# Attention's second run with probabilities as the stationary operand

## The chip, the cores and the metric

The kernel runs on one core of one Trainium2 chip. TensorE does the matrix products; VectorE, ScalarE and GpSimd do the elementwise work; SyncE issues most transfers. TensorE runs at one of two clocks, 1.2 or 2.4 GHz, and the profile shows which one was granted as a share of the higher. The metric is device microseconds of one execution, the median over the runs. Before the change it is 2724.8 us (three runs, 2724.73 to 2725.94).

## The reference, cut to what matters

The program is a small two-layer network: attention, a mixture of experts, an RWKV-like block, Mamba, and a second set of such blocks. The change touches the attention block alone, 8 sequences of 512 tokens, 16 heads of 64:

```python
q, k = _head_rmsnorm(q, q_gamma), _head_rmsnorm(k, k_gamma)
sim = jnp.einsum('bhid,bhjd->bhij', q, k)
sim = jnp.tanh(sim / SOFTCLAMP) * SOFTCLAMP      # 50
sim = sim * DIM_HEAD ** (-0.5)
attn = jax.nn.softmax(sim, axis=-1)
out = jnp.einsum('bhij,bhjd->bhid', attn, v)
out = out.transpose(0, 2, 1, 3).reshape(b, n, HEADS * DIM_HEAD)
return out @ Wo
```

All of it is in float32. The clamp bounds the exponent, so no maximum is subtracted, and the softmax is an exponential, a sum over the keys and a division.

## The kernel before, in words

Attention has two runs. `project_heads` computes q, k and v for all tokens, norms q and k per head, and stores them to a DRAM tensor `qkv`. `attend`, the second run, which the change rewrites, goes over 8 sequences (here: batches) of 8 pairs of heads, 64 pairs in all; the first and the last batch are written out, and the six between are one hardware loop. Tokens are cut into 4 tiles of 128 (`GT`). Each engine runs its own list of instructions in the order of the code (functions `batch`, with `use_at` placing odd jobs in slots), and semaphores link them.

For a pair, TensorE turns q and k (`turn_pair`, 8 transposes of 128x128, L1176), VectorE scales them and splits each into a float32r part and a remainder (L1055 to L1063), and TensorE forms the scores with keys on the partitions (`scores`, 24 float32r products of 512 columns, two heads side by side in the two halves of the array, L1184). ScalarE applies tanh and exp (L1146, L1151) into `pr`. In `values` (L1196) v is the stationary operand, 128x64, and the probabilities move through it 512 columns at a time: 16 float32 products a pair, whose result has the head's dimension on the partitions. The trace records each float32 product as two matmuls and two weight loads ("records" below).

Division: GpSimd adds the four key tiles of `pr` (L1125, L1129). In the slots of `use`, TensorE sums over the partitions with columns of ones ("sums", L1209), VectorE takes reciprocals of 128x512 (L1077), TensorE spreads them over the partitions ("spread", L1213), and VectorE multiplies (L1082). The last product ("out", L1217) is 8 float32 products of 256 columns for each of 4 token tiles of a batch, added to `x_all` (L1085). After the last pair, "out" and what is left of the spreads runs by itself (`epilogue`).

Loads: one DMA a pair brings q, k and v, 768 KB in pieces of 1536 B, into one of four buffers.

## Time and profile before

| | |
|---|---|
| median of three runs | 2724.8 us |
| the profiled execution | 2724.11 us |
| its span (first to last instruction) | 2722.4 us |
| TensorE (PE) busy | 2221.4 us, 82% |
| VectorE (DVE) busy | 1470.1 us, 54% |
| ScalarE (ACT) busy | 1192.6 us, 44% |
| GpSimd (POOL) busy | 1148.1 us, 42% |
| attention's second run, from its first transfer's issue | 752.1 to 1511.7 us |

The profile is of one execution. Busy times are unions of an engine's instructions; the span is what they all lie in, and the execution's own time is 1.7 us longer than its span. A share over the whole span mixes stages with different limits, so the stretch of the second run is read by itself. "PE" are matmuls, whose ends are modelled, and "PEld" weight loads, which lie beside them; what a group of matmuls costs is read from start to start of the groups and not from the durations, which overlap.

### The profile page before, as it was taken

How to read it: one execution, taken by the hardware profiler on the slowest of the kernel's cores; microseconds unless marked ns; L12 is line 12 of the kernel's file. 1: busy time of each engine (PE TensorE's matmuls, PEld its weight loads, DVE VectorE, ACT ScalarE, POOL GpSimd, SP SyncE). 2: the span in 40 equal slices, each digit the busy share in tenths (PEclk: the TensorE clock that was granted, in tenths of full speed). 3: DMA queues.
4: the chain of work that ended last, by engine and by line, in shares of the span. 5: the costliest groups of instructions: out<-in, count | busy, mean ns of one | idle time of the engine just before them, and what ended most of it. 6: DMA issues, size and time to landing. Idle time of an engine off the chain costs nothing. (4 is left out here: it accounts for less than half of the span.)

```text
span 2722.4 us, 50377 instructions
## 1 busy us (share of the span) xinstructions
PE 2221.4 (82%) x15500; PEld 1545.4 (57%) x15500; DVE 1470.1 (54%) x2269; ACT 1192.6 (44%) x1396; POOL 1148.1 (42%) x712
## 2 busy tenths in 40 slices
PE   4079994999879999999998508999587953999978
PEld 1079993777634555455544307998364531666646
DVE  4933334776634444443453593333584568666667
ACT  2022223666567666766673102222123433666622
POOL 2034443777757656765663103444001112444400
PEclk9589996999989999999998858999798975999989
DMA  4859944666632222222220456994301100000001
GB/s 154 328 165 300 300 110 129 200 201 188 190 124 82 71 77 69 89 67 76 69 89 8 150 217 192 303 299 85 106 31 56 58 31 23 24 31 31 24 28 46
DMA packets 246786, 328.35 MB, mean 121 GB/s; under 512 B 12577, under 2 KB 213665, under 8 KB 234017
## 3 DMA queue, kind: packets, MB, share of 16 engines
q1 hardware_dynamic: 228256, 301.93, 33.8%
q0 software_dynamic: 18432, 25.18, 4.9%
q8 instruction: 55, 0.90, 0.1%
q14 instruction: 43, 0.34, 0.0%
HBM read 230.60 MB, written 100.66 MB: 122 GB/s over the span
## 5 line engine op out<-in xcount | busy, mean ns | idle before, releaser
L1129 POOL TENSOR_TENSOR attn_total<-attn_total,attn_pr 128x1024 f32<-128x1024 f32 x128 | 303.9, 2374 | 206.1 <-ACT attn_pr L1151 198.0
L1146 ACT ACTIVATE attn_pr<-attn_pS 128x1024 f32<-128x1024 f32 x256 | 248.1, 1021 | 224.9 <-PE attn_pS L1184 224.9
L1151 ACT ACTIVATE attn_pr<-attn_pr 128x2048 f32<-128x2048 f32 x128 | 244.8, 1912 | 9.8
L1196 PE MATMUL attn_pO<-attn_pr,attn_qkv 128*64 128x512 f32 x1024 | 248.0, 605 | 1.3 <-ACT attn_pr L1151 1.3
L869 POOL TENSOR_TENSOR heads_rn<-heads_ss,const_minus_half 128x16 f32<-128x16 f32 x64 | 207.0, 3248 | 78.0 <-DVE heads_ss L825 77.3
L631 PE MATMUL moe_b_pH<-moe_b_xgT,moe_b_w 128*128 128x128 f32 x1536 | 185.7, 280 | 0.0
L631 PE MATMUL moe_a_pH<-moe_a_xgT,moe_a_w 128*128 128x128 f32 x1536 | 185.1, 280 | 0.0
L631 PEld LDWEIGHTS moe_b_pH<-moe_b_xgT,moe_b_w 128*128 128x128 f32 x1536 | 176.9, 194 | 7.9 <-issue 7.9
L631 PEld LDWEIGHTS moe_a_pH<-moe_a_xgT,moe_a_w 128*128 128x128 f32 x1536 | 176.3, 193 | 7.9 <-issue 7.9
L1125 POOL TENSOR_TENSOR attn_total<-attn_pr 128x1024 f32<-128x1024 f32 x64 | 152.3, 2380 | 60.9 <-ACT attn_pr L1151 56.4
L938 PE MATMUL heads_pc<-heads_w,heads_xT 128*128 128x512 f32 x384 | 153.3, 399 | 8.7 <-DVE heads_xT_lo L818 8.7
L938 PE MATMUL heads_pc<-heads_w,heads_xT_lo 128*128 128x512 f32 x384 | 153.7, 400 | 0.0
L938 PE MATMUL heads_pc<-heads_w_lo,heads_xT 128*128 128x512 f32 x384 | 153.1, 399 | 0.0
L882 ACT ACTIVATE heads_qkv<-heads_pc 128x512 f32<-128x512 f32 x192 | 113.5, 591 | 84.9 <-PE heads_pc L938 84.9
L702 DVE TENSOR_TENSOR moe_b_hb<-moe_b_pH,moe_b_b 128x1024 f32<-128x1024 f32 x48 | 58.8, 1225 | 163.9 <-PE moe_b_pH L631 163.9
L702 DVE TENSOR_TENSOR moe_a_hb<-moe_a_pH,moe_a_b 128x1024 f32<-128x1024 f32 x48 | 58.8, 1225 | 163.1 <-PE moe_a_pH L631 163.1
L1196 PEld LDWEIGHTS attn_pO<-attn_pr,attn_qkv 128*64 128x64 f32 x1024 | 62.1, 136 | 121.2 <-issue 116.4
L1072 DVE COPY attn_raw<-attn_pO 128x512 f32<-128x512 f32 x64 | 44.3, 692 | 151.6 <-PE attn_pO L1196 147.5
L1184 PE MATMUL attn_pS<-attn_qT,attn_kT 64*128 64x512 f32 x512 | 115.5, 447 | 10.5 <-DVE attn_spread L1111 10.5
L1217 PE MATMUL attn_px<-attn_wo,attn_o 128*128 128x256 f32 x512 | 121.9, 393 | 2.3 <-DVE all_x L1085 1.5
L1217 PEld LDWEIGHTS attn_px<-attn_wo,attn_o 128*128 128x128 f32 x512 | 96.8, 194 | 40.1 <-issue 22.7
L829 DVE TENSOR_TENSOR heads_qkv<-heads_qkv,heads_rn 128x1024 f32<-128x1024 f32 x64 | 78.4, 1226 | 74.3 <-POOL heads_rn L869 74.3
(411 smaller groups left out, 4823.0 us busy)
## 6 DMA issues: line engine op xcount, KB each, us to landing
moe_a_w<-in_w SPq DMA_DIRECT2D x48, 1024.0 KB, 6.1
qkv<-heads_qkv SPq DMA_DIRECT2D x96, 512.0 KB, 3.3
attn_qkv<-qkv SPq DMA_DIRECT2D x64, 768.0 KB, 4.4
moe_b_w<-in_w SPq DMA_DIRECT2D x48, 1024.0 KB, 6.1
moe_a_w<-in_w SPq DMA_DIRECT2D x48, 256.0 KB, 8.8
moe_b_w<-in_w SPq DMA_DIRECT2D x48, 256.0 KB, 8.8
all_x<-x SPq DMA_DIRECT2D x16, 512.0 KB, 5.9
gz<-mamba_proj_gz SPq DMA_DIRECT2D x32, 256.0 KB, 2.0
```

The costliest lines, as they stand in the source:

```text
L631: last = pe.matmul(pH[:, v, j, :], w1[:, u, c, j * P:(j + 1) * P], xgT[:, v, c, :], start=(c == 0), stop=(c == KC - 1))
L702: dve.tensor_tensor(hb[:, u % 2], pH[:, u % 2], bias, ALU.add).then_inc(h_biased, 1)
L869: pool.tensor_tensor(rn[:, t, a], ss[:, t, a], const.minus_half[:, 0:HEADS], ALU.pow).then_inc(rn_ready, 1)
L882: act.activation(qkv[:, t, j // 2, heads, :], pc[:, j, :].rearrange("p (h d) -> p h d", d=DH), ACT.Copy).then_inc(chunk_kept, 1)
L938: last = pe.matmul(pc[:, j, :], x[:, c, tokens], by[:, c, columns], start=(c == 0 and m == 0), stop=(c == KC - 1 and m == 2))
L1125: pool.tensor_tensor(total[:, p], pr[:, b, :, 0, :], pr[:, b, :, 1, :], ALU.add).then_inc(added, 1)
L1129: pool.tensor_tensor(total[:, p], total[:, p], pr[:, b, :, j, :], ALU.add).then_inc(added, 1)
L1146: act.activation(pr[:, p % 2, :, j, :], pS[:, j % 2], ACT.Tanh).then_inc(tanh_ready, 1)
L1151: act.activation(keys, keys, ACT.Exp, scale=CLAMP * DH ** -0.5).then_inc(exp_ready, 1)
L1184: last = pe.matmul(pS[:, j % 2, v, :], keys[rows, p % 2, j * P:(j + 1) * P], queries[rows, p % 2, :], start=(k == 0), stop=(k == 2))
L1196: last = pe.matmul(pO[rows, :], qkv[:, p % 4, j, 2, rows], pr[:, p % 2, v, j, :], start=(j == 0), stop=(j == GT - 1))
L1217: last = pe.matmul(px[:, 0:D], o[:, p, tokens], wo[:, p, :], start=(p == 0), stop=(p == PAIRS - 1))
```

## The change

The products of `values` are turned round: a 128x128 block of the probabilities is stationary and v moves, 64 columns of it and one column of ones, so that the sum over the keys comes out as column 65. Tokens are then on the partitions, and the division is by a reciprocal of 128x4 and one multiplication per head (`divide`). TensorE turns the quotients (`turn_back`, 4 transposes a pair), VectorE splits them into a float32r part and a remainder (`keep`), and `last_product` has three float32r products in place of each float32 one. It runs in halves of 4 pairs, one a step. GpSimd's additions, the "sums" and the "spread" are gone. q and k are no longer turned by TensorE: a pair's q and k come in by four DMAs of 32 partitions each in pieces of 128 B, block by block, and VectorE turns the 32x32 blocks (`dve.transpose`); v comes by two DMAs in pieces of 256 B. `qkv` in DRAM is laid out with q, k and v apart. The output weights are split into two float32r parts once, at the start.

```diff
-                            sp.dma_start(qkv_dram[bass.ds(n, 1), :, t * P:(t + 1) * P, a, :].rearrange("n q p d -> p (n q) d"),
+                            sp.dma_start(qkv_dram[bass.ds(n, 1), :, a, t * P:(t + 1) * P, :].rearrange("n q p d -> p (n q) d"),
...
-                def load(n, p):
-                    sp.dma_start(qkv[:, p % 4].rearrange("p t a d -> p t (a d)"),
-                                 qkv_dram[bass.ds(n, 1), p].rearrange("n (t p) a d -> p (n t) (a d)", p=P)
-                                 ).then_inc(qkv_landed[p % 4], 16)
+                def load_qk(n, p):
+                    for c in range(4):
+                        rows = slice(32 * c, 32 * c + 32)
+                        sp.dma_start(qk[rows, p % 4].rearrange("i a (b j) -> i (a b) j", j=32),
+                                     qkv_dram[bass.ds(n, 1), p, 0:2, :, rows].rearrange("n a (b i) j -> i (n a b) j", i=32)
+                                     ).then_inc(qk_landed[p % 4], 16)
+
+                def load_v(n, p):
+                    for v in range(2):
+                        at = (DH + 1) * v
+                        sp.dma_start(vs[:, p % 4, :, at:at + DH],
+                                     qkv_dram[bass.ds(n, 1), p, 2, :, DH * v:DH * v + DH].rearrange("n (t p) d -> p (n t) d", p=P)
+                                     ).then_inc(v_landed[p % 4], 16)
...
+                    dve.transpose(flat[:, 0, :], qk[:, p % 4, 0, :]).then_inc(q_turned, 1)
+                    dve.transpose(flat[:, 1, :], qk[:, p % 4, 1, :]).then_inc(k_turned, 1)
...
+                def divide(n, p, v):
...
+                    dve.reciprocal(rec[:, v, :], both[:, :, 0 if v else DH]).then_inc(rec_ready, 1)
+                    dve.tensor_tensor(o[:, p % 2, :, DH * v:DH * v + DH], both[:, :, v:DH + v],
+                                      rec[:, v, :].unsqueeze(2).to_broadcast([P, GT, DH]), ALU.mult).then_inc(normed, 1)
+                def keep(n, p):
...
+                    dve.tensor_copy(oT[:, p, :], pT[:]).then_inc(oT_high, 1)
+                    dve.tensor_tensor(oT_lo[:, p, :], pT[:], oT[:, p, :].bitcast(F32), ALU.subtract).then_inc(oT_ready, 1)
...
-                wait_at(act, pv_ready, m + 1, ready)
-                wait_at(act, added, 3 * m + 3, ready)
+                if not (fixed(m) and m < 2):
+                    wait_at(act, value_psum[1], m - 1, ready)
...
-                    for j in range(2 * a, 2 * a + 2):
-                        for v in range(2):
-                            rows = slice(DH * v, DH * v + DH)
-                            last = pe.matmul(pO[rows, :], qkv[:, p % 4, j, 2, rows], pr[:, p % 2, v, j, :],
-                                             start=(j == 0), stop=(j == GT - 1))
+                    for t in range(GT):
+                        for j in range(GT):
+                            last = pe.matmul(pO[:, v, t * (DH + 1):(t + 1) * (DH + 1)], pr[:, p % 2, v, j, t * P:(t + 1) * P],
+                                             vs[:, p % 4, j, DH * v:DH * v + DH + 1], start=(j == 0), stop=(j == GT - 1))
...
-                        for p in range(PAIRS):
-                            last = pe.matmul(px[:, 0:D], o[:, p, tokens], wo[:, p, :], start=(p == 0), stop=(p == PAIRS - 1))
+                    for q in range(4 * half, 4 * half + 4):
+                        for k, (x, by) in enumerate(((oT, wo), (oT, wo_lo), (oT_lo, wo))):
+                            last = pe.matmul(px[:, 0:D], x[:, q, tokens], by[:, q, :], start=(q == 4 * half and k == 0),
+                                             stop=(q == 4 * half + 3 and k == 2))
```

How the order moves is seen on two engines. First TensorE in the loop over the batches, before: the end of one pair and the start of the next (`attn_pS` are scores, `attn_pO` is the product with v, `attn_turned` the turned q and k; L32 rows are waits).

```order
L1184 MATMUL attn_pS<-attn_qT,attn_kT_lo 128x512 x2
L32 ISA
L1196 MATMUL attn_pO<-attn_pr,attn_qkv 64x512 x4
L1176 MATMUL attn_turned<-const_ident,attn_qkv 128x128 x8
L32 ISA
L1184 MATMUL attn_pS<-attn_qT,attn_kT 128x512 x2
L1184 MATMUL attn_pS<-attn_qT_lo,attn_kT 128x512 x2
L1184 MATMUL attn_pS<-attn_qT,attn_kT_lo 128x512 x2
```

The same place after the change (`attn_pT` are the turned quotients, `attn_px` is the last product):

```order
L1183 MATMUL attn_pS<-attn_qT,attn_kT_lo 128x512 x2
L32 ISA x3
L1195 MATMUL attn_pO<-attn_vs,attn_pr 128x65 x16
L1205 MATMUL attn_pT<-const_ident,attn_o 128x128 x4
L32 ISA
L1183 MATMUL attn_pS<-attn_qT,attn_kT 128x512 x2
```

Twice a pair, 4 products of 512 columns with 64 stationary columns became 16 of 65 columns with 128 stationary ones; between the scores' halves stand 4 transposes where 8 stood.

Then VectorE in the same loop, before: a pair whose slots hold one "spread".

```order
L1072 COPY attn_raw<-attn_pO 128x512
L1055 TENSOR_SCALAR attn_qT<-attn_turned,attn_scale 128x512
L1057 CAST attn_kT<-attn_turned 128x512
L32 ISA
L1059 SCALAR_TENSOR_TENSOR attn_qT_lo<-attn_turned,attn_scale,attn_qT 128x512
L32 ISA
L1063 TENSOR_TENSOR attn_kT_lo<-attn_turned,attn_kT 128x512
```

And one step after the change (`attn_flat` is a pair's q and k turned by VectorE):

```order
L1106 TENSOR_TENSOR all_x<-all_x,attn_px 128x256
L32 ISA x3
L1067 STREAM_TRANSPOSE attn_flat<-attn_qk 128x512
L1068 STREAM_TRANSPOSE attn_flat<-attn_qk 128x512
L32 ISA
L1070 TENSOR_SCALAR attn_qT<-attn_flat,attn_scale 128x512
L1072 CAST attn_kT<-attn_flat 128x512
```

```order
L1078 TENSOR_TENSOR attn_kT_lo<-attn_flat,attn_kT 128x512
L32 ISA x2
L1090 RECIPROCAL attn_rec<-attn_pO 128x4
L32 ISA
L1092 TENSOR_TENSOR attn_o<-attn_pO,attn_rec 128x4x64
L1098 CAST attn_oT<-attn_pT 128x512
L1100 TENSOR_TENSOR attn_oT_lo<-attn_pT,attn_oT 128x512
```

VectorE's list has gained the transposes, the divisions and the splitting of the quotients, and each step has an addition to `x_all`; the large reciprocals and the copies of `attn_raw` are gone.

## Rows read from the trace of the kernel before

**Rows 1.** By stretch: length, PE, PEld, DVE, ACT, POOL busy, clock, DMA share, GB/s.

```profile
971.77:1062.17 90.40, 89.44 (x499) 46.99 (x497) 39.55 (x54) 61.63 (x49) 56.85 (x25) 1.00 0.24 75
1466.10:1511.70 45.60, 34.98 (x112) 18.09 (x110) 10.55 (x13) 3.27 (x3) 5.89 (x3) 0.81 0.00 1
```

**Rows 2.** Waits in that batch: waiter, awaited, us in total, times, longest.

```profile
ACT attn_pr L1146 <- PE attn_pS L1184: 27.3, 16, 4.0
```

**Rows 3.** Timeline of TensorE: start us, duration us, engine, line, operation.

```profile
971.77 3.72 PE L1217 MATMUL attn_px<-attn_wo,attn_o 128*128 128x256 f32 x16
975.33 1.04 PE L1176 MATMUL attn_turned<-const_ident,attn_qkv 128*128 128x128 f32 x8
...
1000.08 1.94 PE L1196 MATMUL attn_pO<-attn_pr,attn_qkv 128*64 128x512 f32 x8
1001.95 1.09 PE L1176 MATMUL attn_turned<-const_ident,attn_qkv 128*128 128x128 f32 x8
1002.98 0.50 PE L1184 MATMUL attn_pS<-attn_qT,attn_kT 64*128 64x512 f32 x2
...
1004.57 1.94 PE L1196 MATMUL attn_pO<-attn_pr,attn_qkv 128*64 128x512 f32 x8
...
1062.17 3.72 PE L1217 MATMUL attn_px<-attn_wo,attn_o 128*128 128x256 f32 x16
```

**Rows 4.** Timeline of weight loads in Mamba's projection, L1633 moving 32 columns.

```profile
2121.50 0.55 PEld L1633 LDWEIGHTS mamba_proj_pbc<-mamba_proj_theta_w,mamba_proj_xT 128*128 128x128 f32 x4
2121.97 0.30 PEld L1620 LDWEIGHTS mamba_proj_pxz<-mamba_proj_w,mamba_proj_xi 128*128 128x128 f32 x2
```

**Rows 5.** Timeline of TensorE in the second mixture of experts.

```profile
1799.07 3.84 PE L631 MATMUL moe_b_pH<-moe_b_xgT,moe_b_w 128*128 128x128 f32 x32
1802.74 0.38 PE L621 MATMUL moe_b_pT<-const_ident,moe_b_xg 128*128 128x128 f32 x2
```

**Rows 6.** Timeline of TensorE in the first run, float32r products.

```profile
600.07 0.39 PE L938 MATMUL heads_pc<-heads_w,heads_xT 128*128 128x512 f32 x1
...
602.40 0.40 PE L938 MATMUL heads_pc<-heads_w_lo,heads_xT 128*128 128x512 f32 x1
```

**Rows 7.** Groups by line and form in that batch: busy us, mean ns of one.

```profile
L1151 ACT ACTIVATE attn_pr<-attn_pr 128x2048 f32<-128x2048 f32 x17 | 32.5, 1912 | 1.6
L1146 ACT ACTIVATE attn_pr<-attn_pS 128x1024 f32<-128x1024 f32 x32 | 31.0, 1022 | 27.3 <-PE attn_pS L1184 27.3
L1077 DVE RECIPROCAL attn_rec<-attn_px 128x512 f32<-128x512 f32 x2 | 6.7, 3358 | 6.1 <-PE attn_px L1209 6.1
L1055 DVE TENSOR_SCALAR attn_qT<-attn_turned,attn_scale 128x512 fp32r<-128x512 f32 x8 | 6.0, 744 | 0.0
L1057 DVE CAST attn_kT<-attn_turned 128x512 fp32r<-128x512 f32 x8 | 5.4, 681 | 0.0
L1085 DVE TENSOR_TENSOR all_x<-all_x,attn_px 128x256 f32 x4 | 1.7, 421 | 16.2 <-PE attn_px L1217 16.2
```

**Rows 8.** DMA queue totals of two stretches, 1516.0:1518.5 and 500:530: packets, MB, share.

```profile
q1 hardware_dynamic: 272, 0.05, 11.3%
q1 hardware_dynamic: 10591, 5.42, 61.2%
```

**Rows 9.** Timeline of the second run's start.

```profile
752.07 2.40 SPq L1023 DMA_DIRECT2D attn_qkv<-qkv  x4
...
764.85 0.17 DVE L1103 TENSOR_SCALAR attn_gamma<-attn_gamma 128x16 f32<-128x16 f32 x1 [18.83 <-DMA attn_wo<-in_wo]
...
768.89 0.79 PE L1184 MATMUL attn_pS<-attn_qT,attn_kT 64*128 64x512 f32 x2 [10.50 <-DVE attn_spread L1111]
...
777.96 1.91 ACT L1151 ACTIVATE attn_pr<-attn_pr 128x2048 f32<-128x2048 f32 x1
```

**Rows 10.** Timeline of the second run's end: last scores, last addition.

```profile
1465.78 0.40 PE L1184 MATMUL attn_pS<-attn_qT,attn_kT_lo 64*128 64x512 f32 x2
...
1511.27 0.42 DVE L1085 TENSOR_TENSOR all_x<-all_x,attn_px 128x256 f32<-128x256 f32 x1 [3.81 <-PE attn_px L1217]
```

More of the change, by code:

```diff
@@ L982, in attend, with fixed, back, last_tile @@
         score_ready, tanh_ready, exp_ready = s.sem("score_ready"), s.sem("tanh_ready"), s.sem("exp_ready")
[L983 to L984 removed]
+        value_psum = s.sems("value_psum", 2)
+        rec_ready, normed = s.sem("rec_ready"), s.sem("normed")
+        o_psum, oT_high, oT_ready = s.sem("o_psum"), s.sem("oT_high"), s.sem("oT_ready")
+        px_psum, px_free = s.sem("px_psum"), s.sem("px_free")
         stored = s.sem("stored")
[L987 to L1007 removed]
+        LAST = PAIRS * BATCH
+        def fixed(m):
+            return isinstance(m, int)
+        def back(n, p, k):
+            return (n, p - k) if p >= k else (n - 1, p - k + PAIRS)
+        def last_tile(n, p):
+            if p >= 6:
+                return n, 0, p - 6
+            return (n - 1, 0, p + 2) if p < 2 else (n - 1, 1, p - 2)
         def over_batches(eng, batch):
@@ L1074, in use @@
[L1074 to L1085 removed]
+                    wait_at(dve, value_psum[v], m + 1, ready)
@@ new lines, in step @@
+                def step(n, p):
+                    m = PAIRS * n + p
+                    if not (fixed(m) and m < 2):
+                        divide(*back(n, p, 2), 1)
+                    if not (fixed(m) and m < 7):
+                        add(*back(n, p, 1))
+                    if not (fixed(m) and m >= LAST - 1):
+                        turn_pair(*((n, p + 1) if p + 1 < PAIRS else (n + 1, 0)))
+                    if not (fixed(m) and (m < 1 or m > LAST)):
+                        divide(*back(n, p, 1), 0)
+                    if not (fixed(m) and m < 2):
+                        keep(*back(n, p, 2))
@@ L1097, in batch @@
-                        if here:
-                            use(*here)
-                dve.sem_inc(pv_ready, 2)
+                        step(n, p)
                 dve.sem_inc(px_free, 1)
-                dve.wait_ge(landed, 32)
+                dve.wait_ge(landed, 16)
                 dve.tensor_scalar(gamma[:], gamma[:], 1.0, None, ALU.add).then_inc(setup, 1)
@@ L1167, in _ @@
             def _(pe):
-                def turn_pair(n, p):
-                    m = PAIRS * n + p
-                    if not (isinstance(n, int) and m == 0):
-                        wait_at(pe, q_free, m, ready)
-                        wait_at(pe, k_free, m, ready)
-                    wait_at(pe, qkv_landed[p % 4], 32 * n + (16 * (p // 4) + 16), ready)
-                    for a, count in enumerate((q_turned, k_turned)):
-                        for t in range(GT):
-                            last = pe.transpose(turned[:, a, t * P:(t + 1) * P], qkv[:, p % 4, t, a, :], const.ident[:])
-                        last.then_inc(count, 1)
                 def scores(m, p, j):
@@ L1201, in use @@
-                def use(what, n, which, number):
-                    wait_at(pe, px_free, number + 1, ready)
-                    if what == "sums":
-                        wait_at(pe, added, 3 * PAIRS * n + (12 * which + 18), ready)
-                        for c in range(2):
-                            for p in range(4 * which + 2 * c, 4 * which + 2 * c + 2):
-                                for v in range(2):
-                                    rows = slice(row(p, v) // 32 * 32, row(p, v) // 32 * 32 + 32)
-                                    last = pe.matmul(px[rows, :], column[:, c, :], total[:, p, v, :], start=(c == 0), stop=(c == 1),
-                                                     skip_group_check=True)
-                    elif what == "spread":
-                        wait_at(pe, rec_ready, 2 * n + (which // 4 + 1), ready)
-                        last = pe.matmul(px[:], spread[:, which % 4].rearrange("p v d -> p (v d)"), rec[:], start=True, stop=True)
-                    else:
-                        tokens = slice(which * P, (which + 1) * P)
-                        for p in range(PAIRS):
-                            last = pe.matmul(px[:, 0:D], o[:, p, tokens], wo[:, p, :], start=(p == 0), stop=(p == PAIRS - 1))
@@ L1218, in use, with step @@
                     last.then_inc(px_psum, 1)
-                def batch(n):
-                    for p in range(PAIRS):
-                        m = PAIRS * n + p
+                def step(n, p):
+                    m = PAIRS * n + p
+                    scored = not (fixed(m) and m >= LAST)
+                    if scored:
                         wait_at(pe, q_free, m + 1, ready)
```

234 lines of the change are left out of this document (111 added, 123 removed).

## The prediction

> **What bounds the kernel now.** I read the page first for the stages, then the busy time by stretch, the waits, TensorE's timeline, and last the groups by form for prices. The second run of attention is one stretch of 760 us. In a batch in its middle TensorE is busy 89.44 of 90.40 us at the full clock (1.00, that is 2.4 GHz), while VectorE has 39.55, ScalarE 61.63 and GpSimd 56.85 [rows 1]. ScalarE waited 27.3 us for scores, 16 times [rows 2]: it stands behind TensorE, not before it. So the run is bound by the sum of what TensorE is given. What the change takes from GpSimd and saves in waits of ScalarE is worth nothing here; a batch costs what TensorE's list costs. The batch's length is the distance of two equal groups, 971.77 to 1062.17 = 90.40 us [rows 3], 11.30 a pair.
>
> **TensorE's list for a pair after the change.** Durations overlap, so each price is from start to start.
>
> Scores stay: one half is 1002.98 to 1004.57 = 1.59 us [rows 3], two are 3.18.
>
> The product with v is the big term. Before, half a pair's was 1000.08 to 1001.95 = 1.87 us, 3.74 a pair [rows 3]. Now it is 32 float32 products, 64 records, each with 128 stationary columns and only 65 moving. Moving them is cheap: a record of 256 columns took about 0.223 us (16 of them from 971.77 to the next group at 975.33, 3.56 us [rows 3]), 0.87 ns a column, so 65 columns are 0.057 us. But each record needs its own block of the probabilities loaded. The case with little to move is 32 columns: four loads began at 2121.50 and the next group's at 2121.97, 0.117 us a load [rows 4]. With 128 columns moving, 32 records took 3.67 us, 0.115 each [rows 5]. The pace is the same though four times as much is moved, so it is the load that sets it, and the move lies beside it. I take 0.116: 64 x 0.116 = 7.42 us. Bounds: 0.111, half of that 0.223, which is 128 columns moving with the load wholly hidden, and 0.120, the spacing inside the four loads of rows 4 ((0.55 - 0.19)/3, 0.19 being one load).
>
> The Trainium skill speaks against this change here. "TensorE: Matmul & The Clock Gate", section "LDWEIGHTS (loading the stationary operand)", has a load cost its columns divided by 1.2 in ns, whatever the contraction, which is 107 ns for 128 columns. Rows 4 are 9% above that. By the page's figure the product with v would be 6.83 us a pair and the forecast below would be 2766; by the rows it is 7.42 and 2803.
>
> Turning the quotients: 4 transposes. Eight took 1001.95 to 1002.98 = 1.03 [rows 3]; so 0.51.
>
> Last product: 4 x 3 = 12 float32r records of 256 columns a step. The nearest rows are float32r with 128 stationary and 512 moving columns, ten of them from 600.07 to 602.40, 0.233 us each [rows 6]. 512 columns in the clock granted would be 0.213, so 0.020 is added; for 256 columns I take 0.107 + 0.020 = 0.127, 1.52 us a step. Bounds: 0.117 (half the row) and 0.233 (the whole, if the price did not fall with the columns). It replaces "out", 4 x 3.56 a batch or 1.8 a pair.
>
> Gone from TensorE are the 8 transposes (1.0), "spread" and "sums" and "out". Sum: 3.18 + 7.42 + 0.51 + 1.52 = 12.63 us a pair, 101.0 a batch, against 90.4. The product with v alone costs 3.7 more, and all that is removed gives back 2.4.
>
> **Do the others keep up?** ScalarE: two 1.94 pairs of tanh and two exps of 1.91 [rows 7], 7.7 us of 12.6; its only wait beside the scores is for values two pairs back. VectorE a step: 4 operations of q and k (0.744 x 2 + 0.681 x 2 = 2.85), the two of `keep` (1.36), two multiplications of 128x256 and the addition (0.421 x 3 = 1.26), two small reciprocals (0.17 each, as the smallest instruction of rows 9: 0.34), 5.8 in all, and two 32x32 transposes of 128x512, which the trace does not show. They lie between 0.55 (an element a cycle a little under the 0.68 of the cast) and 3.36 (the slowest VectorE operation of that size [rows 7]). I take 0.7, the cast's: 7.2 us. At 3.36 it would be 12.5 and just under the step. The order on VectorE puts the division that TensorE's next values wait for first in the step, 6.8 us ahead of its use, so its latency is covered; queued behind it are the addition (waits for the last product) and the turning for the next pair, which has until the step's end.
>
> Loads: 4096 pieces of 128 B and 1024 of 256 B a pair, 320 for each of 16 engines, where 512 pieces of 1536 B were. The price by piece: a load in 192 B pieces moved 272 packets in 11.3% of 2.5 us x 16, 16.6 ns each; the stores of 512 B pieces 61.2% of 30 us x 16 over 10591 = 27.7 ns [rows 8]. So 320 x 16.6 = 5.3 us, at most 8.9, of 12.6. Four buffers are filled in turn; SyncE issues q and k after VectorE has turned the buffer's last pair but waits for the values of that pair before v, and the next pair's q and k queue behind: still over two steps (25 us) ahead. The six issues cost 2.2 to 3.6 us (0.6 each [rows 9]), hidden. The rearranged stores of the first run are the same bytes in the same pieces: nothing, at most 2 us either way, since TensorE bounds that run too.
>
> **The two ends.** Start: VectorE waited for the output weights until 764.85, and the scores began at 768.89 [rows 9]. Now it waits for gamma alone, behind four loads of q and k (4096 packets, 4.2 us): about 759.5, plus 3.1 of the old 4.0 and 1.4 of transposes, 764.0. The first batch has no values in its first step, no turning in two, no last product in six: 7.4 + 1.0 + 9.1 = 17.5 off. It has stalls: the first values need both exps, 11.0 us after the first score (777.96 + 1.91 - 768.89 [rows 9]) where the list gets there in 4.8, so 6.2; VectorE then stands before the splitting of the weights (landed near 779 after 20480 packets and 1 MB, 5.4 us of work) while the pair after next waits for it, some 6 (0 to 16); and the low clock at first, 1.6. Together +13.8. End: before, 45.6 us from the last scores [rows 1, 10], with TensorE idle for 10.6 of them. Now what follows the last scores is, in order, a half value (3.7), a last product (1.5), two half values with a turning between (7.9), a last product (1.5), a turning (0.5) and five last products, each with its addition before the next may start (5 x 2.1): 25.6, and 1.4 for a lower clock at the end: 27. ScalarE's last exps (3.9 us) are done within the first two of these.
>
> **The sum.** 8 x 101.0 = 808; less 17.5, plus 13.8, less 5.2 (half a pair's values and the last product of the last step, counted in the end) = 799 to the last scores; plus 27 = 826. From 764.0 that ends at 1590, where the kernel before ended at 1511.7: +78. The profiled execution took 2724.11, its span and 1.7 around it, and 2802 would be its counterpart; the median of the runs is 0.7 above it: 2803.
>
> **Rivals.**
> *Loads hidden, moving columns alone count (faster).* Then a record is 0.057 us, 3.65 a pair, and the pair 8.86, still above ScalarE's 7.7. By the same sum: 8 x 70.9 - 13.8 + 13.8 - 3.3 + 20 = 584, ending at 1348: 164 us less, 2561. For it: weight loads do lie beside matmuls all over the trace. Against it: rows 4, where almost nothing moves and the pace stays at 0.117. Of the sum, a record must cost under 0.097 us for the change to win (78 us over 64 x 63 records = 0.019). The page named above, section "Back-to-back issue gap", has an isolated warm matmul cost its columns over 2.4 plus 2.5 ns; by that rule alone the records would be near this rival's price. Rows 4 and 5 go against it.
> *Load and move one after the other (slower still).* A record is 0.116 + 0.057 = 0.173: +0.057 x 4030 = +230, 3033. Against: in rows 5, 128 columns (0.111 us to move) and a load fit in 0.115.
> *The small pieces bound it (slower still).* It decides from 12.61/320 = 39 ns a packet. At 60 ns, twice the 512 B price, a pair costs 19.2 us: +6.6 x 60, near 3200. For: pieces of 128 B appear nowhere in the trace, and each DMA writes only 32 partitions. Against: 16.6 ns for 192 B.
> *VectorE bounds it:* only with transposes over 3.4 us; then a few tens of us more, at the edge of the range.
>
> **Chances.** Forecast 0.80; slower still by serial loads 0.04, by pieces 0.05, by VectorE 0.03; loads hidden 0.05; in between near the balance 0.03. What a measurement of this kernel can tell from no change is about 0.2%, 5 us. Faster 0.06, same 0.02, slower 0.92. The range: the load at 0.111 to 0.120 gives -20 to +16; the last product at 0.117 to 0.233 gives -8 to +82, of which I take half; the ends -8 to +12. That is 2767 to 2872; I go to 2755 below, since no row shows a load with nothing beside it.
>
> **What would show it.** In the profile after: values' records start 0.115 to 0.12 apart with weight loads back to back; TensorE busy 99% in a batch of 101 us; last product's twelve within 1.5 us; ScalarE waiting for scores some 5 us a pair; DMA share near 0.4; VectorE's transposes under 1 us; first scores at about 764; about 27 us from the last scores to the last addition. Wrong would be a batch under 90 us (loads hidden), TensorE waiting for VectorE's turned q, or loads landing just before use.

## The result

The kernel changed takes 2835.4 us (median of four executions, 2831.8 to 2844.0) against 2724.8: ratio 1.041, interval 1.039 to 1.043. The forecast was 2803. Measured again later beside other kernels it took 2816.2 (six executions, 2801 to 2861): 1.032, interval 1.030 to 1.035. An execution over 1.5% above the fastest of its kernel (2861 here, 2829 of the kernel with the loop written out) counts in the medians and ranges below, but in no ratio. Both ratios stand; why they differ is part of what follows. The executions go by the mean clock that TensorE was granted (as a share of 2.4 GHz): 2801.3 us at 0.913, 2820.3 at 0.906, 2834.9 at 0.902, 2844.0 at 0.900.

Where the 110.8 us of the profiled execution (2834.9 against 2724.11) are: the second run of attention lasts from 752.94 to 1617.93 us, 865.0, where it lasted 759.6 before (752.07 to 1511.69 [rows 9, 10]); that is +105.4. It starts 0.9 us later, and what follows it is 4.4 us longer.

One pass of the loop and the end, by stretch (length, PE, PEld, DVE, ACT, POOL busy, clock, DMA share, GB/s); they answer to [rows 1]:

```profile
1089.70:1192.00 102.30, 100.26 (x834) 89.42 (x834) 49.64 (x105) 61.59 (x48) 0.00 (x0) 1.00 0.38 69
1591.88:1617.93 26.05, 23.00 (x190) 21.89 (x188) 7.48 (x18) 3.27 (x3) 0.00 (x0) 1.00 0.00 1
```

TensorE is busy 100.3 of 102.3 us at the full clock: still the bound, with a longer list (834 records where there were 499). GpSimd has nothing left, VectorE is at half, the DMA share is 0.38.

TensorE's timeline of one pair in it, against [rows 3]:

```profile
1102.23 0.50 PE L1183 MATMUL attn_pS<-attn_qT,attn_kT 64*128 64x512 f32 x2
...
1103.81 3.79 PE L1195 MATMUL attn_pO<-attn_vs,attn_pr 128*128 128x65 f32 x32
1107.43 0.60 PE L1205 MATMUL attn_pT<-const_ident,attn_o 128*128 128x128 f32 x4
1107.97 0.50 PE L1183 MATMUL attn_pS<-attn_qT,attn_kT 64*128 64x512 f32 x2
...
1109.55 3.79 PE L1195 MATMUL attn_pO<-attn_vs,attn_pr 128*128 128x65 f32 x32
1113.15 0.36 PE L1217 MATMUL attn_px<-attn_wo,attn_oT 128*128 128x256 f32 x1
...
1114.75 0.50 PE L1183 MATMUL attn_pS<-attn_qT,attn_kT 64*128 64x512 f32 x2
```

A pair is 1102.23 to 1114.75 = 12.52 us. Read from start to start: two halves of scores 3.16, two halves of values 3.62 + 3.60 (64 records at 0.113), turning 0.54, last product 1.60.

What lies beside it: ScalarE's waits in that pass ([rows 2] before), and VectorE's groups (busy, mean ns), against [rows 7]:

```profile
ACT attn_pr L1156 <- PE attn_pS L1183: 39.2, 16, 4.9
```

```profile
L1067 DVE STREAM_TRANSPOSE attn_flat<-attn_qk 128x512 f32<-128x512 f32 x8 | 5.7, 712 | 2.7 <-PE attn_pS L1183 1.4 <-issue 1.3
L1070 DVE TENSOR_SCALAR attn_qT<-attn_flat,attn_scale 128x512 fp32r<-128x512 f32 x8 | 3.6, 445 | 0.0
```

The 32x32 transposes cost 0.71 and 0.67 us, and scaling q costs 0.445 where it was 0.744 from PSUM [rows 7].

Two things are new. First, TensorE's clock in the first batch (length, PE busy, clock, DMA share, GB/s; kernel changed, profiled execution of the first measurement):

```profile
770.00:790.00 20.00, 19.68 (x90) 0.52 0.42 97
790.00:810.00 20.00, 20.00 (x92) 0.50 0.23 40
810.00:830.00 20.00, 20.00 (x91) 0.50 0.23 40
830.00:850.00 20.00, 20.00 (x107) 0.60 0.23 41
850.00:870.00 20.00, 20.00 (x171) 1.00 0.45 79
```

From about 771 to 846 us TensorE is busy but for 0.3 us and has 1.2 GHz granted; a half's values there take 7.09 us. From the first scores at 761.77 to 872.42 (seven pairs' scores, six steps of values, five turnings, one last product) are 110.65 us; the same list at 2.4 GHz, by the prices above, is 69.7 us. Of the excess of 40.9, waits are 2.9 and the clock 38.0.

This low clock is not the one of the start. After 20.5 us without work, 2.4 GHz was back before 768, some five us after the first scores, as in the kernel before, where it was back at about 774. Then TensorE waited 2.58 us for ScalarE, and behind this wait the clock fell (stretches, then the first scores behind the wait, then the same place in the kernel before):

```profile
766.00:768.00 2.00, 1.46 (x8) 0.67 0.95 189
768.00:770.00 2.00, 0.00 (x0) 1.00 1.17 184
770.00:772.00 2.00, 1.97 (x12) 0.69 1.15 207
```

```profile
770.03 0.50 PE L1183 MATMUL attn_pS<-attn_qT,attn_kT 64*128 64x512 f32 x2 [2.58 <-ACT attn_pr L1156]
```

```profile
771.75 1.97 PE L1176 MATMUL attn_turned<-const_ident,attn_qkv 128*128 128x128 f32 x8
...
776.16 1.94 PE L1196 MATMUL attn_pO<-attn_pr,attn_qkv 128*64 128x512 f32 x8 [0.67 <-ACT attn_pr L1151]
```

The kernel before had eight transposes and then the first pair's values to do there, and TensorE waited at most 0.67 us; 2.4 GHz stayed. The change took the transposes away and put the first values a step later. So the second pair's scores come at once, and they wait until ScalarE, busy with its first exp, has applied tanh to the first pair's last scores.

Second, TensorE idle where a pass of the loop begins. Its timeline, the last record of one pass and the first of the next, and the branch in the queue of its weight loads (min/median/max ns, first and last start), first of the kernel changed, then of the kernel before:

```profile
984.92 0.28 PE L1217 MATMUL attn_px<-attn_wo,attn_oT_lo 128*128 128x256 f32 x1
...
987.41 0.50 PE L1183 MATMUL attn_pS<-attn_qT,attn_kT 64*128 64x512 f32 x2 [2.21 <-issue]
...
L1247 PEldq COMPARE_BRANCH  x6: 83/3374/3542, 983.0 to 1494.8; - x6
```

```profile
L1011 PEldq COMPARE_BRANCH  x6: 83/215/215, 924.5 to 1376.3; - x6
```

The branch back took 3.4 us where it took 0.2, and TensorE stood idle 2.0 to 2.2 us five times, 10.4 in all, waiting for nothing that the profile shows. The distance of the branches gives the mean pass of any of these kernels: (1494.8 - 983.0) / 5 = 102.36 us here, 90.36 before.

### The profile page after: what moved, and what is told of

It is laid out like the page before. It is cut to its first block and busy times, and to the rows that moved or that the text cites. A ratio compares the mean times of both kernels' runs of the same rounds, so it can differ in the third digit from the quotient of the medians.

```text
span 2833.0 us, 57415 instructions
## 1 busy us (share of the span) xinstructions
PE 2340.2 (83%) x18188; PEld 1913.7 (68%) x18188; DVE 1551.4 (55%) x2663; ACT 1193.5 (42%) x1396; POOL 693.2 (24%) x518
## 5 line engine op out<-in xcount | busy, mean ns | idle before, releaser
L1195 PEld LDWEIGHTS attn_pO<-attn_vs,attn_pr 128*128 128x128 f32 x4096 | 490.3, 200 | 48.0 <-issue 47.0
L1195 PE MATMUL attn_pO<-attn_vs,attn_pr 128*128 128x65 f32 x4096 | 508.1, 284 | 0.3 <-ACT attn_pr L1161 0.3
L1090 DVE RECIPROCAL attn_rec<-attn_pO 128x4 f32<-128x4 f32 x128 | 23.3, 182 | 371.5 <-PE attn_pO L1195 286.5
L1183 PE MATMUL attn_pS<-attn_qT,attn_kT 64*128 64x512 f32 x512 | 119.7, 463 | 33.5 <-DVE attn_kT_lo L1078 20.5
L1183 PE MATMUL attn_pS<-attn_qT_lo,attn_kT 64*128 64x512 f32 x512 | 106.1, 409 | 0.0
L1183 PE MATMUL attn_pS<-attn_qT,attn_kT_lo 64*128 64x512 f32 x512 | 105.6, 406 | 0.0
L1183 PEld LDWEIGHTS attn_pS<-attn_qT,attn_kT 64*128 64x128 f32 x512 | 50.5, 192 | 61.0 <-issue 46.3
```

The source lines that it names most:

```text
L1090: dve.reciprocal(rec[:, v, :], both[:, :, 0 if v else DH]).then_inc(rec_ready, 1)
L1183: last = pe.matmul(pS[:, j % 2, v, :], keys[rows, p % 2, j * P:(j + 1) * P], queries[rows, p % 2, :], start=(k == 0), stop=(k == 2))
L1195: last = pe.matmul(pO[:, v, t * (DH + 1):(t + 1) * (DH + 1)], pr[:, p % 2, v, j, t * P:(t + 1) * P], vs[:, p % 4, j, DH * v:DH * v + DH + ...
```

## The experiments

Theories after the result. T1: a record of the values costs the load of its 128 columns. T2: the surplus over the forecast is the low clock in the first batch, not waits. T3: the branch over the longer body costs TensorE 2 us a pass. T4: the parts that are not the turned product (q and k by VectorE, float32r in the last product) are gains that could be had with v stationary.

| kernel | median us | range | ratio to before | mean pass |
|---|---|---|---|---|
| changed, first / second measurement | 2835.4 / 2816.2 | 2832-2844 / 2801-2861 | 1.041 / 1.032 | 102.36 / 104.16 |
| 128 columns moved | 2807.7 | 2805-2812 | 1.031 | 103.56 |
| loop written out | 2796.9 | 2786-2829 | 1.025 | |
| six products more a step | 2819.8 | 2818-2826 | 1.036 | 102.46 |
| last product float32 | 2839.5 | 2824-2858 | 1.044 | 104.20 |
| 70 products ahead | 2809.3 | 2804-2814 | 1.032 | 102.62 |
| values float32r | 2580.2 | 2580-2608 | 0.951 | 71.84 |
| values float32r, written out, 70 ahead | 2573.5 | 2568-2589 | 0.945 | |
| before, VectorE turns q, k | 2712.6 | 2708-2714 | 0.996 | 88.28 |
| the same, turning first | 2808.6 | 2806-2813 | 1.032 | 102.38 |
| the same as the first, last product float32r | 2915.7 | 2911-2921 | 1.071 | 114.40 |
| before, values float32r | 2634.8 | 2633-2636 | 0.967 | 78.62 |

(The 95% intervals of the ratios reach at most 0.005 to either side; each ratio is to the kernel before measured beside it, 2722.5 to 2724.8.)

**More columns moved (T1).**

```diff
-pe.matmul(pO[:, v, t*(DH+1):(t+1)*(DH+1)], pr[...], vs[:, p % 4, j, DH*v:DH*v + DH + 1], ...)
+pe.matmul(pO[:, v, t*P:(t+1)*P], pr[...], vs[:, p % 4, j, v:v + P], ...)
```

> Each product with the values moves 128 columns of the v tile in place of 65; the 63 more are computed and not used, and the result is the same. If a record costs what loading its 128 stationary columns costs and the moving lies beside the next load: 128 columns take 0.111 us to move (a record of 256 took 0.223), under the 0.113 that a record takes now, so the time stays at 2835, up to +15 where the two meet so closely. If load and move add up: 63 more columns at 0.87 ns are 0.055 us, times 4096 records +225, 3060. If the moving sets the pace already (0.113 is 65 columns at 1.74 ns): 0.223 a record, +450, 3285.

Measured 2807.7. TensorE's timeline in a pair of it:

```profile
1112.23 3.84 PE L1195 MATMUL attn_pO<-attn_vs,attn_pr 128*128 128x128 f32 x32
1115.91 0.60 PE L1205 MATMUL attn_pT<-const_ident,attn_o 128*128 128x128 f32 x4
```

32 records take 3.68 and 3.59 us (1118.03 to 1121.62, the second half), 7.27 a pair against 7.22: twice the columns for 0.05 us. The move lies beside the load, and T1 stands against both rivals (+225, +450). That the whole is faster than 2835 is the clock again: the profile has 0.95 in 770:790 and 1.00 from there to 950. A third rival, a fixed price of any record whatever it loads, is out by the trace of the kernel before, in Mamba's scan:

```profile
2320.95 1.08 PE L2026 MATMUL mamba_scan_p_y<-mamba_scan_mat,mamba_scan_xw 128*32 128x128 f32 x32
2321.96 0.65 PE L2039 MATMUL mamba_scan_p_so<-mamba_scan_xe,mamba_scan_bcs 128*64 128x256 f32 x4
```

There 32 float32 records with 32 stationary columns take 1.01 us, 0.032 each. Nor is 0.113 the price of 128 stationary columns in every type: four bfloat16 records with 128 of them (48 rows, L1996) took 0.22 us there (2316.45 to 2316.67), 0.055 each.

**Values in float32r (T1 from the other side).** Probabilities and v are rounded to float32r, and nothing makes up for it.

```diff
+dve.tensor_copy(vr[:, p % 4], vs[:, p % 4])             # vr is float32r
-pe.matmul(pO[...65 columns], pr[...], vs[...], ...)
+pe.matmul(pO[...66 columns], pr[...].bitcast(F32R), vr[...], ...)
```

> The kernel changed, with the product of probabilities and v in float32r: one record a product in place of two. What is changed of the computation: probabilities and v (cast by VectorE, 0.45 us a pair) are rounded to float32r and no second product makes up for it. Theory (a record costs the load of its 128 columns, 0.113 us, whatever the type): 32 records fewer a pair, -3.6 us x 64 = -231, 2604; TensorE's list is then 8.9 us a pair, still over ScalarE's 7.7. Rival 1: the price goes with the product, not the record (a float32r load as dear as two): 2835. Rival 2: a load of float32r is cheaper still and ScalarE bounds: 7.7 a pair, 2530.

Measured 2580.2. A half of a pair's values:

```profile
1104.92 1.97 PE L1205 MATMUL attn_pO<-attn_vr,attn_pr 128*128 128x66 f32 x16
1106.73 0.66 PE L1215 MATMUL attn_pT<-const_ident,attn_o 128*128 128x128 f32 x4
```

16 records in 1.81 us: again 0.113 each, at half the number. The pair is 8.97 us (1101.74 to 1110.71). T1 forecast -231; it is -236 from the second measurement, -255 from the first. That the total comes so close is luck in part: the gap at the passes' start went as well, and a new wait of 9.6 us for VectorE's cast of v came in the first batch. The pass is the better measure: 30.5 us shorter (102.36 to 71.84), which is 8 x (12.52 - 8.97) and the gap of 2.1. And the branch in this kernel's queue takes 0.2 us again:

```profile
L1256 PEldq COMPARE_BRANCH  x6: 76/212/225, 912.6 to 1271.8; - x6
```

**The loop written out (T3).**

```diff
-with pe.Fori(1, BATCH - 1) as n:
-    batch(n)
+for n in range(1, BATCH - 1):                            # and so on every engine
+    batch(n)
```

> The six passes of the second run's loop are written out one after another on all engines, nothing else. If TensorE's idle 2.2 us at the start of each later pass (five times, the queue's branch took 3.5 us) comes from the branch back over the longer body: those go and the time falls by 8 to 11 us, 2826. If it is an ordinary wait that only fell there, or fetching code costs the same in a straight line: no change, 2835, and the idle time appears at other places.

Measured 2796.9; the kernel changed in the second measurement 2816.2. The gaps are gone: from 850 to 1550 us TensorE is busy all 700, where the kernel changed has 689.6 in the first measurement and 688.4 in the second. That is the 10 us of T3. The rest is the clock: part is luck at the start (here 2.4 GHz came back at about 801), but part belongs to the gap. In the second measurement of the kernel changed, three of the five gaps came with a stretch at 1.2 GHz (timeline and stretches of two of them):

```profile
961.66 0.80 PE L1183 MATMUL attn_pS<-attn_qT,attn_kT 64*128 64x512 f32 x2 [2.57 <-issue]
...
1168.36 0.50 PE L1183 MATMUL attn_pS<-attn_qT,attn_kT 64*128 64x512 f32 x2 [2.30 <-issue]
```

```profile
960.00:965.00 5.00, 3.34 (x15) 0.66 0.68 117
965.00:970.00 5.00, 5.00 (x45) 1.00 0.13 20
...
1170.00:1180.00 10.00, 10.00 (x48) 0.50 0.15 23
```

So a pass was 104.16 there and 102.36 in the first measurement. The branch is dear in every kernel with 802 to 834 TensorE records a pass (3.4 to 3.7 us), and cheap with 499 (before) and 578 (values in float32r): the boundary lies between. What it consists of was not tested. Code fetched again is likely: the instruction queue q8 moved 52 packets in 900:1500, but 2 in the kernel before in 900:1400 and 4 in the one with values in float32r in 880:1300; with the loop written out it moves 40 with no gap.

**The clock of the first batch (T2).** Three kernels.

```diff
+if fixed(m) and m < 6:                                   # a: in each of the first six steps
+    for k in range(6):
+        pe.matmul(px[:], kT[0:DH, p % 2, 0:P], qT[0:DH, p % 2, :], ...)
```

> In each of the first six steps TensorE is given six float32r products of 512 columns more, into the last product's PSUM bank, which nothing reads then: 36 records, 8 us of work at 2.4 GHz and 16 at 1.2. In the kernel changed, TensorE was busy 100% from 770 to 848 us with 1.2 GHz granted, and the first batch took 38 us more than its list at 2.4 GHz. If what TensorE does there (scores of 64 rows and products that each load anew, nothing else) is what keeps the clock low, 2.4 GHz is granted some steps earlier and the time falls by 10 to 30 us, 2815. If the clock comes back at its own time whatever TensorE does: the 36 records add 8 to 16 us, 2845 to 2850. If the low clock is not the reason for the 38 us: also +8.

```diff
+for k in range(70):                                      # b: ahead of the first scores
+    pe.matmul(px[:, 0:P], const.ident[:], const.ident[:], ...)
```

> The kernel changed, and ahead of its first scores TensorE is given 70 products of the identity with itself (128 columns, about 16 us at 2.4 GHz) in the time in which it waits for q and k (idle from 741 to 762). Theory: 1.2 GHz is granted in the first batch because TensorE stood idle for 20 us before it; busy, it enters the batch at 2.4 and the 38 us do not come: 2797, and the runs lie closer together than 2832 to 2844. Rival: the scores and values of the first batch bring the clock down by themselves: 2835. If the 70 products run past the landing of q and k: up to +10 on either.

c: the kernel changed again, unaltered.

> The kernel changed, unaltered, measured beside the others. Its lists of the first batch are the same as in the kernel with the loop written out (2786 to 2829 in six runs) and, but for the last product, as in the one with the float32 last product (2824 to 2858). If the moment at which 2.4 GHz is granted again in the first batch differs from execution to execution: five runs spread over some 20 to 40 us, 2800 to 2850, and the granted clock of each goes with its time. If it is fixed by the kernel: 2832 to 2844 again.

Measured 2819.8, 2809.3 and 2816.2. c settles that the moment differs from execution to execution: five of the six lie in 2801 to 2827, a spread of 26 us where 20 to 40 was expected, with the granted clock in step; its profile (2820.3) has 2.4 GHz from about 791, that of the first measurement from 846, with the same list. Against c, a shows nothing: its time lies within the spread, and the 8 to 16 us of work that it adds are of the size of any gain. b came out between its theory (2797) and its rival (2835), and its trace takes the theory's reason away. TensorE's timeline in it:

```profile
768.98 0.50 PE L1183 MATMUL attn_pS<-attn_qT,attn_kT 64*128 64x512 f32 x2
...
776.22 0.79 PE L1183 MATMUL attn_pS<-attn_qT,attn_kT 64*128 64x512 f32 x2 [3.26 <-ACT attn_pr L1156]
...
779.08 3.81 PE L1195 MATMUL attn_pO<-attn_vs,attn_pr 128*128 128x65 f32 x32
```

The 70 products could start only at 751.25 (they stood behind the wait for GpSimd's ones) and pushed the first scores from 761.8 to 769.0. The batch was entered at 2.4 GHz, but after 3.26 us of waiting for ScalarE the clock was down again (0.50 in 776:778), and here it came back within 4 us. The five executions lie within 10 us. In the last kernel below, with the same 70 products, it fell after the same wait (3.27 us) and stayed at 0.50 to about 815, with TensorE busy nearly throughout. So: the low clock is the surplus (T2 against waits). It does not come from the 20 us of idle ahead of the batch, which b filled from 751 on, but behind the wait for ScalarE ahead of the second pair's scores: all nine traces with the turned product have it, 2.4 to 3.3 us long, and in all nine the clock falls during it or within 1.5 us. No run filled this wait alone, so that it is the cause is argued from the traces. How long the low clock lasts, with TensorE busy nearly all the time, was anything from 3 to 75 us; what decides that stays open.

**The last product back in float32.**

```diff
-for k, (x, by) in enumerate(((oT, wo), (oT, wo_lo), (oT_lo, wo))):
-    last = pe.matmul(px[:, 0:D], x[:, q, tokens], by[:, q, :], ...)
+last = pe.matmul(px[:, 0:D], oT[:, q, tokens], wo_raw[:, q, :], ...)
```

> The output projection is one float32 product per pair of heads, as in the kernel before, in place of three float32r products: 8 records of 256 columns a step at 0.223 us (1.79) in place of 12 at 0.133 (1.60). The theory that TensorE's list is the bound and the float32r product costs 0.12 a record: +0.2 us a step in 64 steps, +12, 2847. If the float32r version had given nothing: 2835; if it is the cost of the change (a float32r record as dear as one of 512 columns): -60.

Measured 2839.5, with a spread (2824 to 2858) that hides 12 us. The profile does not need the median: its 8 records take 1.87 us (1103.60 to 1105.47) and its pair 12.83 against 12.52. Three float32r products are 0.27 to 0.31 us a step cheaper than one float32 product, some 18 us in the run.

**The parts without the turned product (T4).** The kernel before, with q and k turned by VectorE:

```diff
-last = pe.transpose(turned[:, a, ...], qkv[:, p % 4, t, a, :], const.ident[:])      # TensorE, 8 a pair
+dve.transpose(flat[:, 0, :], qk[:, p % 4, 0, :]); dve.transpose(flat[:, 1, :], qk[:, p % 4, 1, :])
```

> The kernel before with one part of the change alone: q and k come from memory in 32x32 blocks and are turned by VectorE, in place of eight transposes of TensorE per pair of heads. v stays stationary, the sums stay on GpSimd, the division stays as it was; the weights of the last product are waited for only ahead of its first use. If this part of the change was good and hidden (VectorE's 1.4 us more a pair, 4096 small pieces of DMA): TensorE's list falls by 1.03 us a pair, 66 in all, and its first scores come 7 us earlier: 2724 - 73 = 2651. If VectorE's longer queue holds up the spreads and divisions for which TensorE waits: 20 to 40 less gain, 2671 to 2691. If the small pieces or VectorE are what made the change slow: no gain or a loss, 2724 or more.

In it, the last product in float32r as well:

```diff
-dve.tensor_tensor(o[:, which, :], raw[:, which, :], px[:], ALU.mult)
+dve.tensor_tensor(raw[:, which, :], raw[:, which, :], px[:], ALU.mult)
+dve.tensor_copy(o[:, which, :], raw[:, which, :])
+dve.tensor_tensor(o_lo[:, which, :], raw[:, which, :], o[:, which, :].bitcast(F32), ALU.subtract)
```

> The last kernel, and in it the last product in three float32r products per pair of heads (24 records of 256 columns a tile in place of 16 float32 ones), the quotients split by VectorE (two operations more a pair), q, k and v in two buffers each in place of four. A tile of 24 records at 0.119 and 0.2 for its start is 3.06 us where it was 3.56, four a batch, 8 batches: -16 from the last kernel, 2635. Rival: the two operations more on VectorE stand ahead of the next spread and TensorE waits 0.8 us a pair: +50, so no better than the last kernel. With two buffers the loads must land within one step (10 us); a load takes about 3.

And, without that, VectorE's order altered:

```diff
 for p in range(PAIRS):
+    turn_pair(next pair)
     keep_raw(last pair); use(...)
-    turn_pair(next pair)
```

> The kernel before with q and k turned by VectorE, as in the run that gained 12 us, and VectorE's order altered: it turns the next pair's q and k first in a step, ahead of keeping the last pair's product and of the spread's multiplication. Theory: the 61 us that were missing there (66 fewer of TensorE's list, 10 gained) came from this order, in which turning (4.3 us) stood behind two waits for TensorE and TensorE waited for kT_lo (24.6 us in 500, 0.8 a pair) and ScalarE for the scores behind it: 2655 to 2680. Rival: GpSimd's sums hold VectorE up (its scaling of q took 1.21 us on average beside them, 0.45 without) and the wait stays: 2700 to 2712. Rival 2: ScalarE's chain of tanh and exp (7.7 us a pair, and each waits for the last) is the bound: 2690.

Measured 2712.6, 2915.7 and 2808.6: 10 us gained against the 2722.5 measured beside it, where 73 were expected, and two losses where gains were. T4 falls. In the first, TensorE's work in 87 us is 81.3 us, so the 8.2 us a batch did leave its list, but the pass shortens by 2.1 (90.36 to 88.28): VectorE's turning, 4.3 us behind two waits, ends too late, and TensorE waits 4.8 us for it in that stretch. In the one with the order altered the wait changed places and grew (TensorE's waits for it from 740 to 1700 us: in total, times, longest):

```profile
PE attn_pO L1208 <- DVE attn_raw L1093: 105.3, 37, 5.0
```

Idle that often, TensorE also had less clock: 0.95 granted in 910:1410, and 0.87 in the kernel with more for VectorE, where the kernel before has 1.00. The kernel with more for VectorE shows another cause as well. (Its two buffers for each load are not it: no engine waited for q, k or v to land.) Its timeline:

```profile
1008.90 2.39 POOL L1155 TENSOR_TENSOR attn_total<-attn_pr 128x1024 f32<-128x1024 f32 x1 [0.37 <-PE attn_px L1235]
...
1009.82 1.76 DVE L1106 CAST attn_o<-attn_raw 128x512 fp32r<-128x512 f32 x1
...
1014.01 5.33 POOL L1159 TENSOR_TENSOR attn_total<-attn_total,attn_pr 128x1024 f32<-128x1024 f32 x2 [2.72 <-ACT attn_pr L1182]
1014.32 2.83 DVE L1081 SCALAR_TENSOR_TENSOR attn_qT_lo<-attn_flat,attn_scale,attn_qT 128x512 fp32r<-128x512 f32 x1
```

The cast takes 1.76 us and ends 0.3 us after GpSimd's addition (1011.29), and the subtraction of 2.83 us begins 0.3 us after two more have begun; in the kernel changed, with GpSimd idle, the cast of k takes 0.42. Scaling q from SBUF took 1.21 us on average in the first of these kernels, against 0.445 in the kernel changed; its cast of k (0.42) and its transposes (0.71 and 0.67) took no longer on average (900 to 1300 us) than with GpSimd idle. In the kernel before nothing of this was seen: those operations read PSUM there (0.744 and 0.681 [rows 7]) while GpSimd was busy 57 of 90 us [rows 1]. The Trainium skill has this rule: in "SBUF — State Buffer", section "SBUF: two separate sides", VectorE in its two-port mode or with two SBUF inputs and GpSimd share a port pair as an exclusive lock, held for a whole instruction. The trace agrees: the cast of 1.76 us, which takes 0.43 at its shortest, ended with GpSimd's addition. So the change's parts hang together: with the sums off GpSimd, VectorE's operations on q and k from SBUF took 0.42 to 0.75 us every time. What share of the two losses this lock has, and what the order and the clock, was not separated.

**Float32r values with v stationary.** Here too probabilities and v are rounded; v is padded with 64 columns of zeros, so that both heads add into one bank.

```diff
-last = pe.matmul(pO[rows, :], qkv[:, p % 4, j, 2, rows], pr[:, p % 2, v, j, :], ...)
+last = pe.matmul(pO[:], vr[:, p % 4, j, P * v:P * v + P], pr[:, p % 2, v, j, :].bitcast(F32R), ...)
```

> The kernel before, v stationary, with the product of probabilities and v in float32r: v is cast by VectorE into blocks padded with 64 columns of zeros, so that both heads add into one bank. What is changed of the computation: probabilities and v are rounded to float32r. 8 records of 512 columns a pair in place of 16: -1.87 us x 64 = -120, 2604, if TensorE's list stays the bound (9.4 us a pair; GpSimd has 7.1, ScalarE 7.7). With the casts (0.45 to 2.4 us beside GpSimd) and waits as in the kernels that shortened this list before: 2650 to 2680. If it beat 2580, turning the product would have been the wrong way for float32r too.

Measured 2634.8, between the 2604 of TensorE's list alone and the 2650 to 2680 with waits: the pass is 78.62, 11.7 us less where 15 left TensorE's list; over the whole run, not in a pass, it waits 11.8 us for ScalarE and 20.7 where VectorE's reciprocals stand ahead. That is 55 us slower than the turned product in float32r. The layout that loses in float32 wins in float32r. Its own price, the records, is halved; and GpSimd, the spreads and VectorE's long reciprocals are gone from the chain, which the waits point to but no run tested by itself.

**All together.** The turned product in float32r (same rounding), the 70 products, the loop written out.

> The kernel changed with three edits together: the product with v in float32r (2580 alone), the 70 products ahead of the first scores, and the loop written out. Probabilities and v are rounded to float32r. If the gains add: 2580, less 10 for the loop, less 15 to 20 for the clock (in that run 1.2 GHz was granted from 762 to about 797, half of 35 us): 2550 to 2555. If the loop's 10 us were hidden by a shorter list or the clock's price does not recur: 2565 to 2580.

Measured 2573.5, 0.945 of before [0.944, 0.946], the fastest of the study, but only 7 us under the 2580.2 and not 25 to 30: the branch had cost nothing at 578 records a pass, so writing the loop out could give nothing, the 70 products delayed the first scores to 771.2, and the clock fell again as told above. The range expected where the gains do not add, 2565 to 2580, holds it.

## Why the prediction came out as it did

The direction and the mechanism in the loop were right: the values' loads bound, and 2835 and 2816 lie in the range of 2755 to 2872. Both are above the 2803, because the first batch's clock was mis-sized and the passes' gap was left out. By its steps, for the profiled execution (end of the run forecast 1590, measured 1617.9):

- **A pair:** 12.63 forecast, 12.52 measured. Values 7.42 against 7.22 (0.113 a record, inside 0.111 to 0.120); turning 0.51 against 0.54; last product 1.52 against 1.60, inside its bounds and near the lower; scores 3.18 against 3.16. Over 56 pairs -6.2 us. By the Trainium skill ("TensorE: Matmul & The Clock Gate", section "LDWEIGHTS (loading the stationary operand)") a load of 128 columns is 107 ns, which gave 6.83 a pair; the measured 7.22 lies nearer the rows' 7.42. Of the Trainium skill's section "Back-to-back issue gap" (same page) the prediction says that its rule comes near the price of the rival with hidden loads. By that rule 65 columns would be 0.030 us, an estimate, and so half of the rival's 0.057; the measured 0.113 is far from both.
- **Start:** first scores 764.0 forecast, 761.8 measured: -2.2.
- **First batch, the term that was mis-sized.** 13.8 us of stalls were forecast: 6.2 for the first exps, 6 for the splitting of the weights, and 1.6 for a low clock. Measured were 2.9 us of waits and 38.0 of low clock: +27, or +26 with the cheaper list of that batch. The first two shrank because of the third: TensorE at half clock is hardly ahead of ScalarE, and the splitting (output weights landed at 777.7) ended unnoticed. The 1.6 was taken over from the kernel before, where the full clock came back after five us of scores. So it did here too. What the prediction missed is the second fall: it foresaw that TensorE would wait for the first exps, and it priced only the waiting, and behind that wait 1.2 GHz was granted for another 75 us. The one row that hints at it, 0.81 granted in the last 45.6 us with TensorE idle for 10.6 of them [rows 1], was used for the end alone, and no bound was put on the clock at the start. That the fastest execution, 2801, is so near the 2803 is luck: with the other terms as measured here (some +6 together), its first batch must have been some 7 us cheaper than forecast, an estimate, since that execution has no trace.
- **Loop:** the forecast multiplied a pair by 64 and had no term for the pass: +10.4 in five gaps (+11 with the first record after each).
- **End:** 27 forecast, 26.0 measured, all of it at 2.4 GHz, where 1.4 us of the forecast were for a lower clock.
- **After the run:** the forecast had nothing, measured +4.4. Hardly any of it lies in the second mixture of experts: its last product begins 106.5 us later than before (2007.8 against 1901.3), and the run itself ends 106.2 later. Mamba's scan begins 108.6 later (2409.4 against 2300.8), and the program ends 110.6 later. Not pursued.

Sum: -2.2 + 26 - 6.2 + 11 - 1.0 + 4.4 = 32, and 2834.9 - 2802 is 32.9.

- **Others hidden:** yes. ScalarE waited 39 us for scores in a pass, 4.9 a pair (forecast 5). VectorE's transposes took 0.69 on average (0.7), its step 6.2 us (7.2; scaling q and the cast of k took 0.445 and 0.42 from SBUF where the rows from PSUM had 0.744 and 0.681). DMA share 0.38 (0.4), each of the four loads of q and k landed after 2.9 us (median).
- **Rivals:** hidden loads, serial loads, the small pieces and VectorE as the bound are all out by the trace; serial loads by the kernel with 128 columns too.

My expectations behind the result missed more than the forecast: T4's three kernels by 62, 281 and 129 to 154 us, each because I subtracted from TensorE's list and did not redo VectorE's schedule. The extra products in the first batch were expected to bring 2815 or 2845 and brought 2820, which decides nothing.

## What to carry to other kernels

Count matrix records, not columns: in float32 and float32r one with 128 stationary columns costs 0.113 us even where only 65 move, and float32 has two of them for a product where float32r has one, so the operand to hold still depends on the type. When work moves to another engine, redo that engine's order and its neighbours' use of SBUF: a list 66 us shorter gained 10. And where the kernel is bound by TensorE, look for its idle microseconds, at a loop's branch or at a wait early in a stage, since the clock can stay down long after them, and price such a wait with a range for the clock; measure such a kernel in many executions before arguing over 20 us.

## What the runs showed of the hardware

- Behind an idle stretch of 2.58 us, 1.2 GHz stayed granted for 75 us with TensorE busy but for 0.3 us; in another execution of the same kernel for 24 us. In the nine traces with the turned product, from the first scores to the end of the loop, the clock fell at each of four idle stretches of 3.3 us, at 11 of 32 of 2.0 to 2.7 us and at none of four of 1.3 to 1.5 us.
- A branch back over 802 to 834 TensorE records took 3.4 to 3.7 us and left TensorE idle for 1.3 to 2.6 us; over 499 or 578 records it took 0.2.
- Float32 records with 128 stationary columns followed each other in 0.113 us (65 moving) and 0.114 (128 moving), float32r ones in 0.113 (66 moving).
- VectorE's cast and scaling of 128x512 from SBUF: 0.42 to 0.45 us alone, and up to 2.6 beside a GpSimd addition of 2.4 us; from PSUM the same two took 0.68 to 0.75 us every time, with GpSimd busy 57 of 90 us.
- VectorE's 32x32 transposes of 128x512 float32: 0.71 and 0.67 us. Loads of q and k in pieces of 128 B, 4096 of them in four transfers: each landed in 2.9 us, and with those of v they took 37% of the DMA engines' time in the loop.
